# Graph convolution: scores as extra columns of the left product, softmax left unnormalised, layer 1 two batches behind

## The edit

- The scores become 128 extra columns of the left product: the high and low parts of the transposed hidden rows lie beside the left weights in one tensor, and nine matmuls of 512 columns give both. The six float32 score passes go.
- Exponentials are written to PSUM. They are multiplied with masked adjacency parts (upper, lower, diagonal) that GpSimd makes once per batch. Nothing is divided: the norm after the context takes out the row's factor, and the epsilon is carried as an extra column of the context.
- Weights and bias rows are centred at the start (their row mean is subtracted), so that the context has mean zero: the statistics of the context on VectorE become one Square with accumulation on ScalarE. Gain and shift of layer 0 go into the Relu after the transpose, on ScalarE.
- The biases of left and right are added in one VectorE operation over 128x768, their high parts made in one ScalarE operation; both low parts are made on GpSimd.
- Layer 1 runs two batches behind layer 0; the context product of a half runs inside the next half, between its right and self products.
- The query and key biases of the attention stage are loaded by the same 24 loads, but within the graph convolution, at batches 3 to 6.

```diff
+        wh_hi = [sb(f"a_wh_hi{l}", [128, KC, S + D + S], F32R) for l in range(N_LAYER)]
+        wh_lo = [sb(f"a_wh_lo{l}", [128, KC, S + D + S], F32R) for l in range(N_LAYER)]
...
+        def beside(odd):
+            return (slice(S + D, S + D + S), slice(S, S + D + S), slice(D, D + S), slice(0, D)) if odd else \
+                (slice(0, S), slice(0, S + D), slice(0, S), slice(S, S + D))
...
# VectorE, a half
-                    scores_max(q)
-                    dve.scalar_tensor_tensor(out=e_adj[:, :], in0=expo[:, :], scalar=1.0, in1=adj_in[slot][:, :],
-                                             op0=ALU.mult, op1=ALU.mult, accum_out=e_sum[:, 0:1]).then_inc(s_ea, 1)
-                        context_sum(q, 0 if last else layer)
-                    dve.reciprocal(r_den[:, :], denom[:, :]).then_inc(s_rden, 1)
-                    with_bias(q, layer, L, p_hl, s_p_hl, hl, s_hl_lo, s_hl)
-                    with_bias(q, layer, R, p_hr, s_p_hr, hr, s_hr_lo, s_hr)
...
+                    if not n.first:
+                        projection_self(n.no - 1, n.before)
+                        attention_lo(n.no - 1)
+                    scores_max(n)
+                    if takes_input(n):
+                        input_lo(n, 1)
+                    if makes_residual(n):
+                        residual(n.batch(-4), n.off - 4, n.ring_count(-4))
+                    attention(n)
+                    edges(n)
+                    projections(n)
+                    denominator(n)
+                    if not n.first:
+                        context_sum(n.no - 1, 1 - n.par)
+                    if norms_layer(n, 0):
+                        hidden_lo(n)
...
+                def attention(n):
+                    dve.scalar_tensor_tensor(out=attn[:, :, :], in0=expo[:, 0:S].unsqueeze(1).broadcast_to([128, 2, S]),
+                                             scalar=1.0, in1=adj_parts[slot][:, 0:2, :], op0=ALU.mult, op1=ALU.mult,
+                                             accum_out=sums[n.par][:, 0:1]).then_inc(s_attn, 1)
+                    dve.scalar_tensor_tensor(out=expo[:, 0:S], in0=expo[:, 0:S], scalar=1.0,
+                                             in1=adj_parts[slot][:, DIAG, :], op0=ALU.mult, op1=ALU.mult,
+                                             accum_out=sums[n.par][:, 1:2]).then_inc(s_diag, 1)
...
# GpSimd, a half
+                    if n.norms is not None:
+                        norm_scale(n.no - 2)
+                    if not n.first:
+                        projection_lo(n.no - 1, n.before, s_hl_lo)
+                        projection_lo(n.no - 1, 1 - n.before, s_hr_lo)
+                    if norms_layer(n, 1):
+                        gain_and_shift(n.no - 2, n.norms[1])
+                    if makes_shift(n):
+                        outer_scale(n.batch(-5))
+                    if n.layer == 0 and n.has_batch(1):
+                        adjacency_parts(n, 1)
...
# ScalarE, a half
+                    if n.norms is not None:
+                        variance(n.no - 2, n.par, *n.norms)
+                    if not n.first:
+                        attention_hi(n.no - 1)
+                    if takes_input(n):
+                        input_hi(n, 1)
+                    if n.norms is not None:
+                        norm(n.no - 2, n.par, *n.norms)
+                    act.activation(expo[:, 0:S], scores(n), ACT.Exp, bias=exp_bias[:, 0:1],
+                                   scale=TEMPER_INV, accum_out=sums[n.par][:, 2:3]).then_inc(s_exp, 1)
+                    if makes_x1(n):
+                        outer_norm(n.i, n.off - 5)
+                    if norms_layer(n, 0):
+                        transposed(n)
+                    projections_hi(n.no)
...
# TensorE, a half
+                    product(p_lrl[:, 2 * l, :], n, wh_hi[l][:, :, with_input], wh_lo[l][:, :, with_input]).then_inc(s_p_lu, 1)
+                    wait(pe, s_hlr, n.no)
+                    product(p_lrl[:, 1, projected], n, *(w[l][R - 1][:, :, :] for w in (w_rs_hi, w_rs_lo))).then_inc(s_p_r, 1)
+                    if norms_layer(n, 0):
+                        transposes(n.norms[1], n.no - 2)
+                    if not n.first:
+                        context(n.no - 1, n.before)
+                    wait(pe, s_hs, n.no)
+                    product(p_hs[:, 0:D], n, *(w[l][SELF - 1][:, :, :] for w in (w_rs_hi, w_rs_lo))).then_inc(s_p_hs, 1)
+                    pe.wait_ge(s_attn, n.no + 1)
+                    for a in (UPPER, LOWER):
                         mm = pe.transpose(p_aT[:, a * 128:(a + 1) * 128], attn[:, a, :], ident[:, :])
...
# SyncE
+                    if n.static and 3 <= n.t < 3 + QUARTERS:
+                        load_qk_biases(sp, b_qk, s_bqk, bqk, H, n.t - 3)
...
-                for a in range(2):
-                    for t in range(T):
-                        of = bqk[a, t % 2]
-                        sp.dma_start(b_qk[32 * t:32 * t + 32, a, 0:W], of[0:32, t // 2::2],
-                                     allow_slow_non_contiguous=True).then_inc(s_small, 16)
```

More of the change, by code:

```diff
@@ L80, in phase_graph_conv @@
[L80 to L84, removed]
+        sums = [sb(f"a_sums{p}", [128, 3]) for p in range(2)]
+        edge_sum = sb("a_edge_sum", [128, 1])
+        attn = sb("a_attn", [128, 2, S])
+        aT_hi = sb("a_aT_hi", [128, 2, S], F32R)
+        aT_lo = sb("a_aT_lo", [128, 2, S], F32R)
+        hlr = sb("a_hlr", [128, 2, D])
@@ L123, in phase_graph_conv @@
[L123 to L135, removed]
@@ L152, in phase_graph_conv @@
-        s_centred2 = sem("s_centred2")
-        s_rstd2 = sem("s_rstd2")
-        s_x1 = sem("s_x1")
[L155 to L165, removed]
+        s_t, s_t_full = sem("s_t"), sem("s_t_full")
+        s_hi = [sem(f"s_hi{l}") for l in range(N_LAYER)]
+        s_lo = [sem(f"s_lo{l}") for l in range(N_LAYER)]
@@ new lines, in phase_graph_conv, with __init__, batch, has_batch @@
+        s_var, s_rstd, s_normed = sem("s_var"), sem("s_rstd"), sem("s_normed")
+        s_gained, s_o, s_y = sem("s_gained"), sem("s_o"), sem("s_y")
+        s_stats2, s_mv2, s_var2 = sem("s_stats2"), sem("s_mv2"), sem("s_var2")
+        s_rstd2, s_shift2 = sem("s_rstd2"), sem("s_shift2")
+        s_x1 = sem("s_x1")
+        s_ahi, s_alo = sem("s_ahi"), sem("s_alo")
+        class Half:
+            def __init__(self, i, off, layer):
+                self.i, self.off, self.layer = i, off, layer
+                self.static = isinstance(i, int)
+                self.t = t = i * RING + off
+                self.first = self.static and t == 0
+                self.lead_in = self.static and t < 2
+                self.lead_out = self.static and t >= n_batch
+                steady = i * (2 * RING) + (2 * off - 2 + layer)
+                self.no = t if self.lead_in else N_HALF + t - n_batch - 2 if self.lead_out else steady
+                self.par = off % 2 if self.lead_in or self.lead_out else layer
+                self.odd = off % 2
+                self.before = 0 if self.static and t <= 2 and layer == 0 else 1 if self.lead_out else 1 - layer
+                self.norms_odd = 0 if self.static and self.no == 2 else (off - 1) % 2
+                if self.static and (t == 2 or t == n_batch):
+                    self.norms = 0, (self.no - 2 if t == 2 else n_batch - 1)
+                elif self.lead_in:
+                    self.norms = None
+                elif self.lead_out:
+                    self.norms = 1, n_batch - 3
+                else:
+                    self.norms = layer, self.batch(-1 - 2 * layer)
+            def batch(self, d):
+                return self.i * RING + (self.off + d)
+            def has_batch(self, d):
+                return not self.static or 0 <= self.t + d < n_batch
+            def ring_count(self, d):
+                return self.i * 16 + 16 * ((self.off + d) // RING + 1)
@@ new lines, in norms_layer, with takes_input, makes_residual, makes_shift @@
+        def norms_layer(n, layer):
+            return n.norms is not None and n.norms[0] == layer
+        def takes_input(n):
+            return (n.layer == 1 or n.lead_in) and not n.lead_out and n.has_batch(1)
+        def makes_residual(n):
+            return (n.layer == 0 or (n.static and n.t == n_batch)) and n.has_batch(-4)
+        def makes_shift(n):
+            return (n.layer == 0 or n.lead_out) and n.has_batch(-5)
+        def makes_stats(n):
+            return n.layer == 1 and not (n.static and n.t > n_batch) and n.has_batch(-4)
@@ new lines, in makes_x1, with rows_landed, means_ready @@
+        def makes_x1(n):
+            return n.layer == 1 and n.has_batch(-5)
+        def rows_landed(eng, l, m):
+            if m == 3:
+                eng.wait_ge(s_rows[l], 16 if l == 0 else 16 * 5)
+                return rows[l][:, 0:3, :]
+            eng.wait_ge(s_wload[m], 16 * (l + 1))
+            return w_raw[m][:, :, :]
+        def means_ready(eng, l, m):
+            if (l, m) in MEANS_ACT:
```

(222 more changed lines are left out.)

732 lines of the change are left out of this document (292 added, 440 removed).

## The program it belongs to

```python
u = einsum('bid,bjd->bij', h, h) / sqrt(D)
delta = softmax(u) * adjacency
attn = delta / (delta.sum(-1, keepdims=True) + 1e-10)
hl, hs, hr = h @ wl.T + b_l, h @ ws.T + b_s, h @ wr.T + b_r
ctx = (attn * upper) @ hl + diagonal(attn)[..., None] * hs + (attn * lower) @ hr
o = (ctx - ctx.mean(-1)) / sqrt(ctx.var(-1) + 1e-12) * g + beta
h = relu(o)                       # input of layer 2
# after two layers: x = layernorm(x + h)
```

## Baseline

| what | value |
|---|---|
| median of 3 runs | 2496.54 us (2496.05 to 2499.57) |
| profiled execution, its own time | 2494.59 us |
| its span | 2492.9 us |
| 300 to 700 us (graph convolution): busy PE / DVE / ACT / POOL | 397.96 / 372.30 / 222.46 / 258.76 us of 400, clock 1.00 |
| 0 to 20 us and 20 to 40 us: PE busy | 11.63 and 14.92 us of 20 each |
| 930 to 960 us (end of the stage, start of attention): PE busy | 16.73 us of 30, clock 0.76 |
| 960 to 1000 us: PE busy | 22.65 us of 40, clock 0.75 |

### Its profile

How to read it: one execution, slowest core, us unless ns; L and a number is a source line. 1 busy time by engine, 2 the same in 40 slices (tenths; PEclk the granted TensorE clock), 3 DMA queues, 4 the chain that set the end, 5 groups by cost and what they waited for, 6 DMA issues and landing times. The chain is left out here.

```text
span 2492.9 us, 49738 instructions
## 1 busy us (share of the span) xinstructions
PE 2409.6 (97%) x16672; PEld 2206.3 (89%) x16672; DVE 1707.1 (68%) x4566; ACT 1121.4 (45%) x2588; POOL 1090.8 (44%) x1199
## 2 busy tenths in 40 slices
PE   7999999999999995999999999979999999999997
PEld 7999999999999994888888888869999999999996
DVE  7999999999999992555555555654555555555555
ACT  4555555555555552555555555642222222222221
POOL 4666666666666672022222222341433334333334
PEclk9999999999999997999999999989999999999999
DMA  4111111111111112122222222240111111111110
GB/s 154 47 43 49 45 42 49 44 43 49 42 45 49 42 52 68 44 65 65 65 65 68 70 67 62 78 143 26 48 42 50 38 54 47 50 38 39 56 45 26
DMA packets 105575, 138.04 MB, mean 55 GB/s; under 512 B 11504, under 2 KB 102128, under 8 KB 105456
## 3 DMA queue, kind: packets, MB, share of 16 engines
q1 hardware_dynamic: 105456, 136.43, 17.3%
HBM read 98.64 MB, written 37.75 MB: 55 GB/s over the span
## 5 line engine op out<-in xcount | busy, mean ns | idle before, releaser
L1503 ACT ACTIVATE c_hid<-c_p_f,c_b_col 128x512 f32<-128x512 f32 x192 | 132.5, 690 | 511.1 <-PE c_p_f L1642 504.9
L1549 DVE CAST c_hid_hi<-c_hid 128x512 fp32r<-128x512 f32 x192 | 105.2, 548 | 314.9 <-ACT c_hid L1503 314.9
L1659 PE MATMUL c_p_f<-c_w_hi,c_hid_hi 128*128 128x384 f32 x768 | 258.8, 337 | 4.7 <-DVE c_hid_lo L1551 4.7
L1660 PE MATMUL c_p_f<-c_w_lo,c_hid_hi 128*128 128x384 f32 x768 | 258.9, 337 | 0.0
L1661 PE MATMUL c_p_f<-c_w_hi,c_hid_lo 128*128 128x384 f32 x768 | 257.6, 335 | 0.0
L1640 PE MATMUL c_p_f<-c_xT_hi,k_w_hi 128*128 128x512 f32 x576 | 231.7, 402 | 1.2 <-DVE c_xT_lo L1535 1.2
L1642 PE MATMUL c_p_f<-c_xT_hi,k_w_lo 128*128 128x512 f32 x576 | 226.9, 394 | 0.0
L1451 POOL TENSOR_TENSOR c_r_rms<-c_mean_sq,k_exponent 128x1 f32<-128x1 f32 x64 | 49.1, 768 | 406.1 <-DVE c_mean_sq L1568 406.1
L1641 PE MATMUL c_p_f<-c_xT_lo,k_w_hi 128*128 128x512 f32 x576 | 225.3, 391 | 0.0
L1551 DVE TENSOR_TENSOR c_hid_lo<-c_hid,c_hid_hi 128x512 fp32r<-128x512 f32 x192 | 158.2, 824 | 6.6
L1020 ACT ACTIVATE b_prob<-b_prob,b_neg_max 128x128 f32<-128x128 f32 x512 | 162.0, 391 | 1.0 <-DVE b_neg_max L1093 1.0
(11 more groups left out here) (205 smaller groups left out, 7618.9 us busy)
## 6 DMA issues: line engine op xcount, KB each, us to landing
x_scratch<-k_x_out SPq DMA_DIRECT2D x128, 192.0 KB, 1.9
c_x_in<-x_scratch SPq DMA_DIRECT2D x32, 768.0 KB, 4.5
k_x_ring<-x_scratch SPq DMA_DIRECT2D x68, 192.0 KB, 2.5
a_xT_in<-in_x_T_dram SPq DMA_DIRECT2D x64, 192.0 KB, 2.5
k_x_ring<-in_x_dram SPq DMA_DIRECT2D x64, 192.0 KB, 2.3
b_x_res<-x_scratch SPq DMA_DIRECT2D x64, 192.0 KB, 2.8
out_dram<-c_o_out SPq DMA_DIRECT2D x64, 192.0 KB, 1.9
a_adj_in<-in_adj_dram SPq DMA_DIRECT2D x64, 64.0 KB, 2.1
```

Source lines behind the costliest of these rows:

```text
L1503: act.activation(hid[:, :], p_f1[par][:, :], ACT.Silu, bias=b1_col[:, f:f + 1]).then_inc(s_silu, 1)
L1549: dve.tensor_copy(hid_hi[par][:, :], hid[:, :]).then_inc(s_hid_hi, 1)
L1659: pe.matmul(p_f2[b][:, 0:D], hid_hi[par][:, c], w2_hi[:, f, :], start=(f == 0), stop=False)
L1660: pe.matmul(p_f2[b][:, 0:D], hid_hi[par][:, c], w2_lo[:, f, :], start=False, stop=False)
```

## A guess before measuring

The prediction took TensorE to bound the graph convolution, VectorE close behind. From 2496.5 us it took 62 us for 124 steady halves and 14 us at the change of stage, and added 5 us: 2425 us, range 2402 to 2455.

## On the chip

Faster: a run takes 3.0% less time than it did.

| | kernel before | changed kernel |
|---|---|---|
| median | 2496.3 us | 2419.76 us (2417.65 to 2422.6) |
| ratio | | 0.9695, 95% interval 0.9683 to 0.9706 |
| span of the profiled execution | 2492.9 us | 2418.3 us |

A forecast was written before the change was run, and what follows sets the result against it.

The forecast's parts named there:

- TensorE bounds the graph convolution, with VectorE close behind: Graph convolution before the change: the left product had no idle time ahead of it, a half taking 7.14 us.
- Six float32 score passes for 0.5 us of wider product leave 0.38 us a half: TensorE's scores: passes costing 0.88 us go, nine matmuls growing to 512 columns add 0.5 us, saving 0.38 us a half.
- Small gaps worth 0.12 us should close: TensorE's gaps around scores, transposes and context, about 0.2 us a half, mostly close as context and norms come later: 0.12 us.
- VectorE falls to about 80%: VectorE in the graph convolution loses statistics, reciprocal, one bias add and a low part, falling to about 80% busy.
- 14 us at the change of stage: Change to the attention stage: bias loads no longer stand ahead of the x1 loads, where TensorE waited 15.6 us; 14 us off.
- 5 us for centring at the start: Start of the kernel: centring weights and a later first layer 1 cost about 5 us.
- Slower if GpSimd's two low parts or VectorE's order stall TensorE: Ahead of the context product: a stall of 0.8 us in each half would give 2524 us; chance of slower 0.03.

## Looking back

### Why the time was right and its main reason was not

The main cause: before the change VectorE's in-order work, not TensorE's passes, set the length of a half of the graph convolution; the change takes so much of it away that TensorE sets the half. The half fell from 7.218 us, VectorE's, to 6.702 us, TensorE's without a break; over 121 steady halves that is 62.5 of the 74.6 us between the spans, and 11.3 us more come from the early bias loads. Two runs on the kernel before show the cause: scores in three fp32r passes instead of six float32 ones, with VectorE's work untouched, left the time where it was (2496.96 against 2496.7 us), and VectorE relieved by 0.39 us a half, with TensorE's passes and the order untouched, took 45.8 us off (2451.64 us). The cheaper scores count only behind that: with the scores taken out of the left product again, the changed kernel had halves of 6.881 us. So of the 62.5 us, 40.8 came without them and 21.7 with them.

- **"TensorE bounds the graph convolution, with VectorE close behind."** This is the step that failed, for the kernel before. It was read from PE's busy time of 397.96 us in 400 and from an idle time of 0.0 ahead of the left product. A pipelined matmul's busy time (0.34 us) runs past the start of the next (0.175 us later), so it covers a wait of up to the difference, 0.165 us, each time. The weight loads show what it hides: busy 376.57 us of 400 before, 394.04 us with the same passes when VectorE was made lighter. The Trainium skill, Perfetto Trace Analysis, section Identifying the Most-Contended Engine, calls the busy share of matmuls a bad measure of how close TensorE is to its roofline, and asks for the busy share of the weight loads and for the matmul FLOPs instead. The trace agrees that the matmuls' 397.96 us mislead. But the weight loads do not settle it alone here: before, their 376.57 us stood above VectorE's 372.30, and in the changed kernel, where TensorE sets the half with wider products, they are 374.20 us. VectorE, on the other hand, waited in 400 us for hardly anything but the exponentials, 19.6 us of some 28 us idle, which stand in its own chain (maximum, exponential, product with the adjacency). That row was read, and taken for "close behind".
- **Six float32 score passes for 0.5 us of wider product leave 0.38 us a half.** Mis-sized: taken out of the left product again, they cost the changed kernel 22.8 us, 0.18 us a half. The six passes take 0.58 us and not 0.88; the distance in the trace of before ended at a product that was waiting. The 0.5 us for 128 more columns was right (steps of 0.23 us).
- **Small gaps worth 0.12 us should close.** Everything but the folded scores was worth 0.34 us a half (7.218 to 6.881), and it was VectorE's bound, not a detail beside TensorE's. That the two terms together, 0.50 us, came out beside the measured 0.516 us was luck: the scores were put 0.20 us too high and the rest 0.22 us too low. A difference between two lengths can be right though the reason for one of them is wrong.
- **VectorE falls to about 80% and stops mattering.** It fell to 76% (303.56 of 400 us). With two more statistics operations a half, at 87%, the changed kernel took 2421.84 us, 2.1 us more.
- **14 us at the change of stage.** Alone in the kernel before, the early bias loads took 14.6 us off (2482.05 us). In the changed kernel 11.3 us are gained between the attention stage's first transposes and those that wait for x1.
- **5 us for centring at the start.** It cost nothing: the sixth self product starts at 59.17 us before and at 59.05 us after. The first left product starts at 9.7 us instead of 10.0; the load of its weights is now the first to be issued, at 1.84 instead of 2.75 us. Without this term the forecast would have been 2420 us.
- **Slower if GpSimd's two low parts or VectorE's order stall TensorE.** They do not: from 300 to 700 us the waits view of the changed kernel has no wait of TensorE, and two more statistics operations a half on VectorE left the half at 6.700 us.

Open: what the order (layer 1 two batches behind, context in the next half) is worth. Lighter VectorE work alone gave 45.8 us without it, but TensorE needed 6.86 us a half there; no run kept the old order with VectorE below 6.8 us. In the run with both the lighter VectorE and the cheaper scores, 2454.39 us, TensorE waited again, for VectorE's attention and for GpSimd's low part and hidden rows, while VectorE waited for neither. Whether the old order would have held up a still lighter VectorE is not shown.

### What to carry to other kernels

When two engines are both above 90% busy, ask of each what it waits for: the one whose only waits lie inside its own chain sets the pace, and a matmul engine's busy time may hide waits (here up to 0.165 us ahead of each product). To find out on the chip, make each engine cheaper alone: the one that gives nothing is not the bound. Small loads that a stage needs at its start belong ahead of it: here the queue took 13.7 us to issue 24 of them, 0.57 us each, in front of the large ones.

### What the runs showed of the hardware

A VectorE subtraction of two SBUF tiles waits while GpSimd works on SBUF tiles. Cut from 384 columns to 1, the low part of the right projection still took 471 ns in the mean (870 before). The lines view of that run, 300 to 700 us:

```profile
L634 DVE TENSOR_TENSOR a_hr_lo<-a_hr,a_hr_hi 128x1 fp32r<-128x1 f32 x59 | 27.8, 471 | 0.0
```

In one instance it began at 505.91 us, GpSimd's operation had run since 505.36, and the two ended at 506.39 and 506.38 us. So a part of the 870 ns had been waiting, counted as busy. The Trainium skill, SBUF — State Buffer, section SBUF: two separate sides, says that VectorE with two SBUF inputs and a GpSimd operation that reads SBUF hold one pair of ports exclusively, whoever starts first for its whole length; by that rule the trace agrees. The same can be seen in the product of exponentials and adjacency, both in SBUF. It took 612 ns in the mean for 128 columns before. Near the end of the stage, where GpSimd was idle from 939.42 to 942.36 us, the timeline of the kernel before has it at 0.29 us:

```profile
941.19 0.29 DVE L593 SCALAR_TENSOR_TENSOR a_e_adj<-a_expo,a_adj_in 128x128 f32<-128x128 f32 x1
```

The changed kernel reads the exponentials from PSUM and takes 425 ns for 256 columns. So the busy time of VectorE before was partly GpSimd's doing. By estimate it was about 0.6 us a half: 612 - 290 ns for this product, and 870 - 547 ns for the low part, if it is set beside the other low part of the same size, which took 547 ns. The change removed both operations in that form, and with them these collisions; what the collisions alone were worth in time no run shows.
